# Five row buffers in the experts, other places for weight loads, gathers and attention steps

## The edit

- XN, the row buffers, goes from 4 to 5 (the fifth lies at another address for the first expert than for the others), so buffer t always holds tile t. The gathers of the next expert stand ahead of the copies of kept weights, and those of the first expert ahead of two weight loads.
- In an expert GpSimd issues one weight load, the five scatters, and then two loads; before it was two loads, the scatters, one load.
- Attention steps are no longer spaced by estimated cost. Part A has 88 (before 60), after gate items and down parts; the experts have 168 (156), each after a gate item; part C has none (40).
- For the visits, the rows of the first two are gathered ahead of their weights, and those of a later visit ahead of the scatters of the visit before.
- TensorE waits for the bias ahead of the first scores and not ahead of the list.

```diff
--- before.py
+++ after.py
@@ -39,7 +39,7 @@
 OV = 6
 OV_T = 4
 NTILE = E * MAIN_T + OV * OV_T
-XN = 4
+XN = 5
 YN = 4
 OXN = 8
 SKIP = 1048576.0
@@ -47,8 +47,8 @@
 PX_AT = 14
 OH_AT = 28
 OH_GAP = 3
-STEPS_A = 60
-STEPS_B = 156
+STEPS_A = 88
+STEPS_B = 168
 
 
 def tiles_of(u):
@@ -85,23 +85,11 @@
         (it[0] == "ED")
 
 
-def cost_of(it):
-    if it[0] in ("G", "U"):
-        return 1.75
-    if it[0] == "D":
-        return (1.75, 1.75, 1.3)[it[3]]
-    if it[0] in ("EG", "EU"):
-        return 0.9
-    return {"ED": 2.4, "XT": 0.5, "RX": 0.3, "R": 0.9}.get(it[0], 0.3)
-
-
-def with_steps(items, first, count, state):
-
-
-    total = sum(cost_of(it) for it in items)
-    gap = total / count
-    out, at, done = [], gap, 0
-    t = 0.0
+def with_steps(items, first, count, after, state):
+
+    spots = [n for n, it in enumerate(items) if it[0] in after]
+    chosen = {spots[k * len(spots) // count]: first + k for k in range(count)}
+    out = []
     for n, it in enumerate(items):
         if state["r"] is not None and starts_group(it):
             state["wait"] -= 1
@@ -109,20 +97,14 @@
                 out.append(("R", state["r"]))
                 state["r"] = None
         out.append(it)
-        t += cost_of(it)
-        while done < count and t >= at - 1e-6 and it[0] in ("G", "EG", "D", "XT", "ED"):
-            st = first + done
+        if n in chosen:
+            st = chosen[n]
             out.append(("S", st))
             if st:
                 out.append(("V", st - 1))
                 if st % 64 == 0:
                     state["r"], state["wait"] = st // 64 - 1, 4
-            done += 1
-            at += gap
-            if t >= at:
-                break
-    assert done >= count - 1, (done, count)
-    return out, first + done
+    return out
 
 
 def make_seq():
@@ -133,8 +115,7 @@
     a = merge(a, [("OH", j) for j in range(NT // 2)], OH_AT, OH_GAP, starts_group)
     down = shared_down(0)
     a += merge(down, [("XT", 0, t) for t in range(MAIN_T)], 12, 6, starts_group)
-    part, st = with_steps(a, 0, STEPS_A, state)
-    seq += part
+    seq += with_steps(a, 0, STEPS_A, ("G", "D"), state)
     b = []
     for u in range(E):
         for blk in range(2):
@@ -144,18 +125,11 @@
             b += [("ED", u, t, 0), ("ED", u, t, 1)]
             if u + 1 < E:
                 b.append(("XT", u + 1, t))
-    part, st = with_steps(b, st, STEPS_A + STEPS_B - st, state)
-    seq += part
+    seq += with_steps(b, STEPS_A, STEPS_B, ("EG",), state)
     c = shared_products(1)
     c = merge(c, [("RX", i, d) for i in range(8) for d in range(2)], 8, 4, starts_group)
-    part, st = with_steps(c, st, NSTEP - st, state)
-    seq += part
-    while st < NSTEP:
-        seq += [("S", st), ("V", st - 1)]
-        st += 1
-    last = shared_down(1)
-    seq += last[:2] + [("V", NSTEP - 1)] + last[2:6]
-    seq += last[6:18] + [("R", 3)] + last[18:]
+    seq += c[:2] + [("V", NSTEP - 1)] + c[2:12] + [("R", 3)] + c[12:]
+    seq += shared_down(1)
     return seq
 
 
@@ -257,6 +231,10 @@
     y = [at(f"y{b}", [128, D], F32, H0 + 28672 + 4096 * b) for b in range(YN)]
     xg = [at(f"xg{b}", [128, D], BF16, N0 + 10240 + 2048 * b) for b in range(3)]
     xg.append(at("xg3", [128, D], BF16, L0))
+    xg4 = [at("xg4a", [128, D], BF16, A0 + 40960), at("xg4b", [128, D], BF16, H0 + 24320)]
+
+    def row_tile(u, t):
+        return xg4[min(u, 1)] if t == 4 else xg[t]
 
 
     oT = [at(f"oT{b}", [128, NC8 * 512], BF16, N0 + 8192 * b) for b in range(2)]
@@ -640,20 +618,19 @@
             reload(weights[4])
             reload(weights[5])
 
-            def gather(a, k, bufs, arrived):
+            def gather(a, rows, arrived):
                 g.indirect_dma_start(
-                    bufs[k][:, :], None, xn_h[:, :],
+                    rows[:, :], None, xn_h[:, :],
                     bass.IndirectOffsetOnAxis(ap=idxG[:, a:a + 1].bitcast(U32), axis=0),
-                    bounds_check=last_row, oob_is_err=False).then_inc(arrived[k], 16)
+                    bounds_check=last_row, oob_is_err=False).then_inc(arrived, 16)
 
             def gathers(u):
                 for t in range(MAIN_T):
-                    a = tile0(u) + t
-                    if a >= XN:
-                        g.wait_ge(pe_done, M["pe", "item", ("XT",) + xt_of[a - XN]])
-                    gather(a, a % XN, xg, xg_in)
-
-            xt_of = {tile0(u) + t: (u, t) for u in range(E) for t in range(MAIN_T)}
+                    if u:
+                        g.wait_ge(pe_done, M["pe", "item", ("XT", u - 1, t)])
+                    if u == 1 and t == 4:
+                        g.wait_ge(pe_done, M["pe", "item", ("D", 7, 1, 2)])
+                    gather(tile0(u) + t, row_tile(u, t), xg_in[t])
 
             def scatter(a):
                 if a < E * MAIN_T:
@@ -670,12 +647,13 @@
 
             g.wait_ge(vec_done, M["vec", "tables"])
             C.up("xg_clear")
-            g.memset(xg[3][:, :], 0.0).then_inc(pool_done, 1)
+            g.memset(xg[3][:, :], 0.0)
+            g.memset(xg4[0][:, :], 0.0).then_inc(pool_done, 1)
             g.wait_ge(pool_done, M["pool", "xg_clear"])
             g.wait_ge(pe_done, M["pe", "item", ("U", 0, 1, NFM - 1, 1)])
+            gathers(0)
             reload(("G", 0))
             reload(("U", 0))
-            gathers(0)
             reload(("D", 0))
             reload(("G", 1))
             for u in range(E):
@@ -683,19 +661,19 @@
                     for b in range(2):
                         g.wait_ge(out_sent[b], 16 * 4)
                     g.wait_ge(rest_sent, 16)
+                if u + 1 < E:
+                    gathers(u + 1)
                 for m in "GUD":
                     keep((m, u))
-                if u + 1 < E:
-                    gathers(u + 1)
                 nxt = weights.index(("D", u)) + 2
                 reload(weights[nxt])
-                reload(weights[nxt + 1])
                 if u:
 
                     for b in range(YN):
                         g.wait_ge(y_sent[b], 16 * ((tile0(u) + YN - 1 - b) // YN))
                 for t in range(MAIN_T):
                     scatter(tile0(u) + t)
+                reload(weights[nxt + 1])
                 reload(weights[nxt + 2])
 
             def scatters(u):
@@ -707,27 +685,31 @@
             first_left = weights.index(("D", E - 1)) + 5
             for wt in weights[first_left:weights.index(("D", "s", 1, 1)) + 1]:
                 reload(wt)
+            g.wait_ge(pe_done, M["pe", "V", NSTEP - 1])
+            C.up("og_clear")
+            for b in range(OXN):
+                last = g.memset(oG[b][:, :], 0.0)
+            last.then_inc(pool_done, 1)
+            g.wait_ge(pool_done, M["pool", "og_clear"])
+
+            def visit_rows(u):
+                for t in range(OV_T):
+                    k = tile0(u) + t - E * MAIN_T
+                    if k >= OXN:
+                        g.wait_ge(pe_done, M["pe", "item", ("OX", u - 2, t)])
+                    gather(tile0(u) + t, oG[k % OXN], og_in[k % OXN])
+
+            visit_rows(E)
+            visit_rows(E + 1)
             for u in range(E, E + OV):
-                for t in range(OV_T):
-                    a = tile0(u) + t
-                    k = (a - E * MAIN_T)
-                    if k < OXN:
-                        if k == 0:
-                            g.wait_ge(pe_done, M["pe", "V", NSTEP - 1])
-                            C.up("og_clear")
-                            for b in range(OXN):
-                                last = g.memset(oG[b][:, :], 0.0)
-                            last.then_inc(pool_done, 1)
-                            g.wait_ge(pool_done, M["pool", "og_clear"])
-                    else:
-                        g.wait_ge(pe_done, M["pe", "item", ("OX", u - 2, t)])
-                    gather(a, k % OXN, oG, og_in)
                 for m in "GUD":
                     reload((m, u))
                 if u == E:
                     for b in range(2):
                         g.wait_ge(out_sent[b], 16 * 12)
                 else:
+                    if u + 1 < E + OV:
+                        visit_rows(u + 1)
                     scatters(u - 1)
             scatters(E + OV - 1)
 
@@ -1772,12 +1754,11 @@
                                       wTo[:, d * 512:(d + 1) * 512], start=False, stop=True)
                 elif it[0] == "XT":
                     _, u, tt = it
-                    a = tile0(u) + tt
-                    t.wait_ge(xg_in[a % XN], 16 * (a // XN + 1))
+                    t.wait_ge(xg_in[tt], 16 * (u + 1))
                     for c in range(NC8):
                         mm = t.transpose(
                             p_f[tt % 2][:, :].bitcast(BF16)[:, c * 128:(c + 1) * 128],
-                            xg[a % XN].ap().rearrange("p (j c) -> p c j", c=NC8)[:, c, :],
+                            row_tile(u, tt).ap().rearrange("p (j c) -> p c j", c=NC8)[:, c, :],
                             ident_bf[:])
```

(5 more changed lines are left out.)

## What the kernel has to compute

```python
xn = _layernorm(x)
x = x + attention(xn) + ffn(xn)          # x: (8, 2048, 1024)

# attention: q, k, v = holo_linear(xn), 16 heads of 64, 32 harmonics
attn = softmax(einsum('bhqd,bhkd->bhqk', q, k) * scale)
out = holo_linear(einsum('bhqk,bhkd->bhqd', attn, v))

# ffn: E=8 experts of F=1408, top K=2, and a shared one of 2*1408
g = silu(einsum('td,edf->etf', x, w_gate)) * einsum('td,edf->etf', x, w_up)
expert_out = einsum('etf,efd->etd', g, w_down)
y = einsum('te,etd->td', combine, expert_out)
return y + silu(x @ sw_gate) * (x @ sw_up) @ sw_down
```

## Baseline

| | |
|---|---|
| time, median of 3 runs | 1939.37 us (1934.26 to 1943.16) |
| profiled execution, its own time | 1957.59 us |
| span of its slowest core (core 3) | 1956.0 us |
| spans of the other cores | 1839.9 to 1917.3 us |
| TensorE busy (matmuls) | 1453.6 us, 74% |
| VectorE, ScalarE, GpSimd busy | 724.2, 740.1, 308.5 us |
| chain of waits that ended last: TensorE, DMA, VectorE | 51%, 20%, 13% |
| of it, DMA of the scatter (out<-y,idxG) | 15% |
| mean granted TensorE clock, core 3 | 0.881 |

### Profiler output for the unedited kernel

How to read it: one execution, slowest core, us unless ns; L and a number is a source line. 1 busy time by engine, 2 the same in 40 slices (tenths; PEclk the granted TensorE clock), 3 DMA queues, 4 the chain that set the end, 5 groups by cost and what they waited for, 6 DMA issues and landing times.

```text
span 1956.0 us, 32094 instructions; the slowest of 8 cores (1839.9 to 1956.0 us)
## 1 busy us (share of the span) xinstructions
PE 1453.6 (74%) x11742; PEld 750.1 (38%) x11828; DVE 724.2 (37%) x1306; ACT 740.1 (38%) x693; POOL 308.5 (16%) x266
## 2 busy tenths in 40 slices
PE   2557879959975695865867848688798888998444
PEld 1333333323452442533424435354543233344443
DVE  6544564402241332332414324234242434322444
ACT  2453434523443341532424425244443443500333
POOL 3341000010011112011020110301110000021543
PEclk9768999979998897997989979899899999999555
DMA  5576607081448529176092480925748135021000
GB/s 128 111 164 126 126 4 137 1 182 66 92 92 129 113 38 168 38 107 134 9 172 66 73 169 1 178 66 101 164 87 171 49 81 127 22 87 65 2 2 2
DMA packets 68678, 178.59 MB, mean 91 GB/s; under 512 B 24550, under 2 KB 24550, under 8 KB 66160
## 3 DMA queue, kind: packets, MB, share of 16 engines
q0 software_dynamic: 48320, 129.35, 37.3%
q1 hardware_dynamic: 11888, 46.14, 7.3%
q10 hardware_dynamic: 8320, 1.05, 0.3%
HBM read 305.17 MB, written 125.83 MB: 220 GB/s over the span
## 4 chain that ended last, share of the span: by engine, by line
PE 51%; DMA 20%; DVE 13%; issue 8%; ACT 4%; another core or an unknown queue 2%; POOL 2%; DVEq 1%; ACTq 0%; POOLq 0%; SPq 0%
DMA out<-y,idxG 15%; PE p_f L1729 14%; PE p_f L1795 14%; PE p_f L1764 7%; PE p_sc L1823 3%; PE p_pv L1837 3%; DVE silu_t L1318 3%; DMA xg<-xn,idxG 2%; PE p_sm L1841 2%; PE p_f L1809 2%; ACT tanh_t L1553 2%; DVE sum_t L1402 1%; PE p_sc L1896 1%; DVE oH L1450 1%
## 5 line engine op out<-in xcount | busy, mean ns | idle before, releaser
L1544 ACT ACTIVATE Pt<-p_sc,bias 128x2048 bf16<-128x2048 f32 x256 | 503.0, 1965 | 286.8 <-PE p_sc L1823 275.9
L1795 PE MATMUL p_f<-xT,W 128*128 128x0 bf16 x2816 | 368.8, 284 | 102.0 <-DVE silu_t L1318 53.9
L1553 ACT ACTIVATE tanh_t<-p_f 128x512 f32<-128x512 f32 (+2 forms) x264 | 129.6, 491 | 637.2 <-PE p_f L1795 339.0
L1729 PE MATMUL p_f<-xnT,W 128*128 128x512 bf16 x1408 | 333.9, 389 | 31.0 <-DVE xo L1378 16.0
L1795 PEld LDWEIGHTS p_f<-xT,W 128*128 128x128 bf16 x2816 | 267.2, 101 | 192.3 <-issue 150.6
L1318 DVE SCALAR_TENSOR_TENSOR silu_t<-tanh_t,p_f 128x512 f32<-128x512 f32 (+2 forms) x264 | 146.3, 554 | 370.0 <-ACT tanh_t L1553 227.6
L1729 PEld LDWEIGHTS p_f<-xnT,W 128*128 128x128 bf16 x1408 | 132.2, 99 | 221.2 <-issue 86.0
L1809 PE MATMUL p_f<-W,hT 128*128 128x0 bf16 x880 | 186.3, 360 | 31.0 <-DVE xT L1356 21.6
L1764 PE MATMUL p_f<-W,hS 128*128 128x512 bf16 x704 | 160.6, 382 | 4.7 <-DVE xT L1356 4.7
L1366 DVE TENSOR_SCALAR y<-p_f,wsl 128x512 f32<-128x512 f32 x80 | 59.3, 750 | 271.3 <-PE p_f L1809 146.9
L664 POOL DMA_INDIRECT out<-y,idxG x64 | 100.9, 1577 | 309.4 <-DVE y L1366 153.4
(11 more groups left out here) (264 smaller groups left out, 1045.2 us busy)
## 6 DMA issues: line engine op xcount, KB each, us to landing
W<-w_gate POOLq DMA_DIRECT2D x8, 2816.0 KB
W<-w_up POOLq DMA_DIRECT2D x8, 2816.0 KB
W<-w_down POOLq DMA_DIRECT2D x8, 2816.0 KB
out<-xo SPq DMA_DIRECT2D x24, 512.0 KB
W<-sw_gate POOLq DMA_DIRECT2D x4, 2816.0 KB
W<-sw_up POOLq DMA_DIRECT2D x4, 2816.0 KB
W<-sw_down POOLq DMA_DIRECT2D x4, 2816.0 KB
x_t<-x SPq DMA_DIRECT2D x16, 512.0 KB, 7.2
```

Of the source, the lines that this page charges most:

```text
L1544: s.activation(Pt[st % 2][:, :], p_sc[:, :], AF.Exp, scale=0.125, bias=bias[:]).then_inc(act_done, 1)
L1553: s.activation(tanh_t[:, 0:wide], p_f[0][:, 0:wide], AF.Tanh, scale=0.5).then_inc(act_done, 1)
L1729: mm = t.matmul(p_f[m][:, :], in_slot(wt)[:, w0:w0 + 128], xnT[:, kc * NHALF + k * 512: kc * NHALF + k * 512 + 512], start=(kc == 0), stop ...
L1795: mm = t.matmul(p_f[m][:, 0:wide].shape_from_register(sh_blk), in_slot(wt)[:, w0:w0 + 128], xT[u % 2][:, x0:x0 + wide].shape_from_register ...
```

## A guess before measuring

The prediction took TensorE to set the pace, except where it waits for data queued behind weight loads; 1939 us less 194 gained plus 49 given back made 1794, rounded to 1795 us, range 1735 to 1865 us.

## On the chip

The edit saved 6.3% of the run time.

The kernel after takes 1822.53 us (median of 4, 1819.41 to 1824.85) against 1941.26 us of the kernel before in the same comparison: a ratio of 0.9371, interval 0.9287 to 0.9455.

A forecast was written before the change was run, and what follows sets the result against it.

The forecast's parts named there:

- The main cause: At each expert's end TensorE waits for a y buffer whose scatter-add sits behind two weight loads: 101.4 us over the experts.
- The step on the row buffers: In the experts, five row buffers free GpSimd from waiting for a transpose before it issues the one load ahead; no separate size.
- Wait, clock and refill: At each of eight experts, removing the pause saves 13 us of wait, 5 of clock and 2 of refill: 160 us.
- The 5 us of clock and 2 us of refill: After each expert's pause TensorE restarts at half clock, costing some 5 us, plus 2 us of refill.
- First rows: Rows of the first expert no longer sit behind two weight loads, a 19.0 us wait: 24 us gained.
- Hand-overs of the dense steps: Attention steps at nearly every gate and up pair of an expert cost 0.2 us for each of 168: 34 us lost.
- the rival: In the experts, scores, exponential and tanh cost 1.3 us a pair, 218 us instead of 34: about 1979 us; slower, chance 0.05.
- The 15 us for kept weights: Waits left where kept weights are written ahead of the loads: 15 us lost.
- Tail: In the visits at the end, rows are fetched one visit earlier: about 10 us gained.

## Afterwards

### Why the prediction was right, and where its terms missed

The prediction was 1795 us, range 1735 to 1865 us; measured were 1822.53 us, against 1941.26 us before. Its sum was 194 us gained and 49 us given back, read from core 3, the slowest core before. The main cause held; three sizes did not, and that the sum came within 27 us is in part luck, as an excess in the gains and an excess in the losses cancelled.

**The main cause held.** It said that at each expert's end TensorE waits for a y buffer whose scatter is queued behind two weight loads, and that one load ahead removes nearly all of it. With only the experts' queue changed (one load ahead, two behind, five row buffers), the kernel took 1826.34 us, 0.9357 of the kernel before, which is the whole gain. With only the second load put back ahead of the scatters the finished kernel took at best 1900.82 us (1819.41 us at best without that), and its mean wait for y rose from 21.8 to 76.5 us. The step on the row buffers, that a fifth frees GpSimd from waiting for a transpose, is worth little beside it: with four buffers and the later gathers the finished kernel took 1844.55 us (at best 1826.99), with 1.5 us more in all the experts; only with two loads ahead does it count (mean wait for y 144.2 us with four buffers, 76.5 with five). A first scatter landed 20.99 us after issue behind one load and 39.29 us behind two. The Trainium skill, page "DMA: Bandwidth & Descriptors", section "Two DMAs through the same engine are not ordered", says that descriptors of one queue on one engine start in order but are pipelined; the two durations agree.

**Wait, clock and refill: 20 us an expert, 160 us.** This term came out at about half its size. Of its parts, 13 us of wait fits the core it was read from (8 x 13 = 104, of 106.9 us), but waits for y ran from 62.3 to 110.3 us a core, 83.9 in the mean. The 5 us of clock and 2 us of refill were mis-sized. With the steps where they were and the new queue, the experts of the mean core are 81 us shorter, and that is 71 us of wait, 8 us of matmul time and 3 us of other waits: 9, 1 and 0.3 us an expert. The neighbouring cores of the kernel before say the same: those that wait longer for y do so by 162 us in total over the four pairs, and their experts are longer by 162 us. The 5 us came from one pause, whose half clock after it was real, but some of it is left without the pause: on core 5 of the kernel after the clock still falls to 0.57 for 3 us at the start of an expert. From the slowest core before to the slowest after (both on the slower die of their profile) the experts went from 954.6 to 845.0 us, 120 us without the 10 us of added steps. Core 3's own 212 us and core 5's own 22 us mix the change with a change of the slower die.

**First rows: 24 us.** Mis-sized: the 19.0 us wait went, but with the steps in their old places part A fell only from 352.2 to 346.5 us in the mean. Behind it stood a second wait that the sum left out. While GpSimd's two loads run, the sync engine's first store of xo and the load of xo after it take longer too, and TensorE waits for the sums into xo. With the steps in their old places and the new queue TensorE waits 11.2 us for them at one transpose (core 5). The store is no new delay: on core 3 of the kernel before it was issued at 403.38 us and the next load of xo at 427.84, the same 24 us later, but TensorE was waiting for the rows at that time. Chain of waits of the kernel after, core 3, 395 to 475 us:

```profile
409.61 24.09 DMA out<-xo
433.76 12.25 DMA xo<-x
```

The median of such a store in this kernel is 2.7 us. The same page of the Trainium skill, section "Issuing engines are not separate DMA queues", says that transfers started by different engines interleave on the same DMA engines; this row agrees. In the kernel after, with more steps beside the down products, core 3 has waits of 3.4 and 4.4 us there and a clock of 0.86 between 470 and 490 us.

**Hand-overs of the dense steps: 34 us given back.** This did not come. In the experts of core 3 TensorE waits 0.5 us in all for the exponential, and a gate and up pair with its step takes 2.72 us, as in these starts of the chain of waits, core 5, 700 to 790 us:

```profile
761.78 1.85 PE p_f L1776 x16
764.50 1.85 PE p_f L1776 x16
```

ScalarE's 1.97 us and 0.5 us fit beside it. With the new queue, moving the steps made the mean core's stages shorter by 6 us (A +25, experts +7, C -38), but the fastest time is the same (1819.41 and 1819.60 us); without it, it cost 1.7%. (On another chip, two kernels with the new queue and the visits' old gathers, which differ in the steps alone, took 1826.34 us with the old steps and 1843.15 with the new ones; the intervals of their ratios overlap.) The experts' +7 us is less than the 10 us of the 12 added steps, so no hand-over was paid. So the rival, a chain that costs 1.3 us a pair, did not happen. The 15 us for kept weights did not show either: no wait for y in an expert is over 1.3 us.

**Tail: 10 us.** The mean core gained 14 us, and the mechanism is the one named, rows that are there earlier. With the old gathers TensorE waited 13.7 to 23.4 us a core for rows in the visits, and with the new ones not at all. Die for die, the visits went from 143 to 147 down to 122 us on the faster die and from 155 to 162 down to 152 to 155 us on the slower, which sets the end; there other waits took most of the place of this one. With the finished kernel's gathers for the visits alone put back the kernel took 1843.15 us, an interval that overlaps that of the whole change. The slower die in the visits is also the slower in the experts, 838 to 854 against 808 to 811 us in the kernel after. Cores 0 to 3 end 44 to 81 us before the rest. Which die it is goes with the chip; what makes it slower is open. Gaps of about 0.5 us between matmuls with nothing to wait for were seen in its visits, and no run isolated them.

**The sum.** In the mean core the experts gained 84 us apart from moved steps (for 160), part A 5 (for 24), the visits 14 (for 10) and part C, which the sum left out, 11: 114 us for 194, and the 49 us given back did not come. The time fell by 119 us.

### What to carry to other kernels

When a small transfer frees a buffer that the bottleneck needs soon, look at what stands ahead of it in its queue. Here one 2816 KB load moved behind five scatters, with a fifth row buffer and earlier gathers, took 6% off, with no work removed; with that load alone put back, 81 of the 119 us came back. Price such a wait from several cores and at its own length: here a microsecond less of waiting was worth 1.15 us, and the extra for clock and refill read from one pause was five times too large. Before comparing core with core, see which die is the slower in each profile. Taking work out of a stage that waits for a transfer gains nothing until that wait is gone (here it lost 1.7%), so fix the queue first and repack the engines after it.

### What the runs showed of the hardware

- A pause costs TensorE little more than its length here. In the mean core 71 us less of waiting shortened the experts by 81 us, 8 of them matmul time. The clock does fall. In a pause of core 3 of the kernel before it was 0.99 and then 0.50, the 1.2 GHz level; it was still 0.50 from 770 to 772 us, with TensorE busy throughout, and 0.89 in the next 2 us. Windows, columns as in the rows of the kernel before (length, busy of PE, PEld, DVE, ACT, POOL; clock, DMA share, GB/s):

```profile
750.00:752.00 2.00, 0.00 (x0) 0.00 (x0) 0.00 (x0) 1.26 (x1) 0.00 (x0) 0.99 1.04 186
752.00:756.00 4.00, 0.00 (x0) 0.00 (x0) 0.00 (x0) 0.00 (x0) 0.00 (x0) 0.50 1.12 212
...
770.00:772.00 2.00, 2.00 (x12) 1.39 (x11) 0.37 (x1) 0.38 (x1) 1.60 (x2) 0.50 0.75 83
772.00:774.00 2.00, 2.00 (x18) 1.61 (x17) 0.47 (x2) 0.38 (x1) 1.59 (x2) 0.89 0.64 112
```

- One die is slower with the same code, and which one goes with the chip: the visits are longer on cores 4 to 7 in all four profiles on chip 3 and on cores 0 to 3 in both on chip 2. The six visits took 122 to 123 us on one die and 152 to 156 us on the other in all four kernels with the new gathers. The rows each core works on do not explain it, since the slower die changes on the same rows. Of the 30 us, gaps between matmuls that wait for nothing the profile knows make 3 to 16.
- A 512 KB store that has a median of 2.7 us took 24.09 us while two weight loads ran, with the DMA engines' busy share at 1.02.
